# A gated scan and a binary feed-forward layer in float32: a new order of all engines, four more gate chunks in parts, one scan per chunk, shifts on GpSimd

### Which function is being tuned?

```python
# x: (8, 256, 128), INNER = 256, H = 512, all float32
h = x * rsqrt(mean(x * x) + eps) * w_norm
uv = einsum('bkd,ed->bke', h, W_in);  u, z = silu(uv[..., :256]), uv[..., 256:]
lam = sigmoid(einsum('bki,ji->bkj', u, W_dt) + b_dt)
s[t] = lam[t] * s[t-1] + (1 - lam[t]) * u[t]          # along each sequence of 256, from 0
y = einsum('bki,di->bkd', s * silu(z), W_out)
x1 = layernorm(x + (x + y))
f = gelu(einsum('bsd,hd->bsh', x1, binarize(w1)) + b1) # binarize: mean |w| of a row times sign(w)
out = layernorm(x1 + einsum('bsh,dh->bsd', f, binarize(w2)) + b2)
```

### Which lines change?

The gates of groups 0, 2 and 3 are made in parts (before: of group 2 alone). A chunk's two sequences are scanned in one instruction: the factor at the first position of each sequence is a zero written once. Eps enters the variance through three more values in the statistics that `bn_aggr` reads, so the additions of eps go. GpSimd makes the shifts of those LayerNorms that ScalarE applies, with two instructions each. ScalarE takes over the sums of squares of group 2 and the row scaling of groups 2 and 3. The warm-up matmuls have 64 columns instead of 128. All engines have new orders; DMAs in keep theirs.

```diff
-    squares_by_scalar = [3]
-    squares_by_vector = [0, 1, 2]
-    split_gate = {2}
+    SCANS = 1
+    squares_by_scalar = [2, 3]
+    squares_by_vector = [0, 1]
+    split_gate = {0, 2, 3}
...
+            for stats, eps in ((stats1, 4.0 * LN_EPS), (stats2, LN_EPS)):
+                nc.gpsimd.memset(stats[:, :, 6:8], 0.0)
+                nc.gpsimd.memset(stats[:, :, 8:9], D * eps).then_inc(eps_ready, 1)
+
+            nc.gpsimd.memset(lam_by_seq[:, :, :, :, 0:1], 0.0).then_inc(lam_started, 1)
...
+            def offset2(g, i):
+                a, b = PIECES[g][i]
+                nth_offset = offsets.index((2, g, i))
+                nc.gpsimd.tensor_scalar(neg2[:, g, a:b], mv2[:, g, a:b, 0], -1.0, None, ALU.mult).then_inc(negated, 1)
+                pool.wait_ge(negated, nth_offset + 1)
+                pool.wait_ge(rstd2_ready[g][i], 1)
+                nc.gpsimd.tensor_tensor(shift2[:, g, a:b], neg2[:, g, a:b], rstd2[:, g, a:b],
+                                        ALU.mult).then_inc(shift2_ready[g][i], 1)
...
             split_in(0)
+            split_in(1)
             halve_bdt()
-            split_in(1)
             x_high_first(0)
+            x_high_first(1)
             split_dt()
-            x_high_first(1)
-            sums_of_squares(3)
+            sums_of_squares(2)
             silu("u", 0, 0)
             silu("u", 0, 1)
+            sign_w1()
             silu("z", 0, 0)
-            sign_w2()
-            sign_w1()
+            scale_rows(2)
+            x_high(1)
             silu("z", 0, 1)
             gate(0, 1)
-            x_high(1)
+            x_high(2)
...
-                    nc.tensor.matmul(wide[0][:, 0:P], ones[:], ones[:], start=True, stop=True)
+                    nc.tensor.matmul(wide[0][:, 0:P // 2], ones[:], ones[:, 0:P // 2], start=True, stop=True)
...
-            project_gate(0, 1)
-            project_gate(0, 0)
+            project_gate_by_parts(0, 1)
             turn_x(2)
+            project_gate_by_parts(0, 0)
             project_in("u", 1, 0)
+            project_in("u", 2, 1)
             project_in("u", 1, 1)
+            project_in("u", 2, 0)
+            project_gate(1, 0)
+            project_gate(1, 1)
+            project_out(0)
+            project_gate_by_parts(2, 0)
...
-                for b in range(B):
-                    at = slice(b * SEQ, (b + 1) * SEQ)
-                    nc.vector.tensor_tensor_scan(s[:, g % 2, c, at], lam[:, g % 2, c, at], s[:, g % 2, c, at],
-                                                 0.0, ALU.mult, ALU.subtract).then_inc(scan_done[g][c], 1)
+                nc.vector.tensor_tensor_scan(s[:, g % 2, c], lam[:, g % 2, c], s[:, g % 2, c],
+                                             0.0, ALU.mult, ALU.subtract).then_inc(scan_done[g][c], 1)
...
-                    nc.vector.bn_aggr(mv2[:, g, j], stats2[:, g, j]).then_inc(var2_ready, 1)
-                dve.wait_ge(var2_ready, n + b - a)
-                nc.vector.tensor_scalar(vare2[:, g, a:b], mv2[:, g, a:b, 1], LN_EPS, None,
-                                        ALU.add).then_inc(vare2_ready[g][i], 1)
+                    nc.vector.bn_aggr(mv2[:, g, j], stats2[:, J * g + j]).then_inc(var2_ready, 1)
...
             mean_squares(0, 0, 2)
             mean_squares(0, 2, 4)
+            split_in_low(0)
+            split_in_low(1)
             scale_rows(0, 0, 2)
-            split_in_low(0)
             scale_rows(0, 2, 4)
             mean_squares(1)
             x_low_first(0)
-            split_in_low(1)
+            x_low_first(1)
             split_dt_low()
-            x_low_first(1)
             scale_rows(1)
-            mean_squares(2)
+            u_high(0, 0)
+            u_high(0, 1)
+            u_low(0, 0)
+            u_low(0, 1)
             sums_of_w2()
```

More of the change, by code:

```diff
@@ L28, in gated_scan_then_binary_ffn @@
     assert D == P and GT % SEQ == 0 and TOK % GT == 0
-    steps = [("u", 0, 0), ("u", 0, 1), ("z", 0, 0), ("z", 0, 1), ("l", 0, 1), ("l", 0, 0), ("u", 1, 0), ("u", 1, 1),
[4 rows of a table removed]
+    steps = [("u", 0, 0), ("u", 0, 1), ("z", 0, 0), ("z", 0, 1), ("l", 0, 1), ("l", 0, 0), ("u", 1, 0), ("u", 2, 1),
[4 rows of a table added]
     nth = {step: i for i, step in enumerate(steps)}
@@ L41, in gated_scan_then_binary_ffn @@
     PIECES = [[(0, 4)], [(0, 4)], [(0, 2), (2, 4)], [(0, 2), (2, 3), (3, 4)]]
-    STORES = [(0, [0]), (2, [0]), (1, [0]), (2, [1]), (3, [0]), (3, [2]), (3, [1])]
-    rows_order = [("s", 0, 0), ("a", 0, 0), ("s", 1, 0), ("s", 2, 0), ("y", 0, 0), ("s", 3, 0), ("y", 1, 0), ("y", 2,
-                  0), ("y", 2, 1), ("y", 3, 0), ("y", 3, 2), ("y", 3, 1)]
+    STORES = [(0, [0]), (1, [0]), (2, [0]), (2, [1]), (3, [0]), (3, [1]), (3, [2])]
+    rows_order = [("s", 0, 0), ("s", 1, 0), ("s", 2, 0), ("a", 0, 0), ("y", 0, 0), ("s", 3, 0), ("y", 1, 0), ("y", 2,
+                  0), ("y", 2, 1), ("y", 3, 0), ("y", 3, 1), ("y", 3, 2)]
     assert len(rows_order) == G + 1 + sum(len(p) for p in PIECES)
@@ L52, in gated_scan_then_binary_ffn, with emptied @@
     TURN_BANKS = 2
+    SCANS = 1
+    X1B = 1
     JH = J // 2
     HALF = JH * P
-    squares_by_scalar = [3]
-    squares_by_vector = [0, 1, 2]
-    split_gate = {2}
+    squares_by_scalar = [2, 3]
+    squares_by_vector = [0, 1]
+    split_gate = {0, 2, 3}
     WARM = 10
+    offsets = [(1, 0, 0), (1, 2, 0), (2, 0, 0), (2, 2, 0), (2, 2, 1)]
     def unit(kind, g, piece=0):
         return rows_order.index((kind, g, piece))
+    def emptied(n):
+        return n + 1
     def tiles_before(g, i):
@@ L135, in gated_scan_then_binary_ffn @@
         lam = sb("lam", [P, 2, C, GT])
+        lam_by_seq = lam[:].rearrange("p g c (b t) -> p g c b t", t=SEQ)
+        t_by_seq = t[:].rearrange("p g c (b t) -> p g c b t", t=SEQ)
         s = sb("s", [P, 2, C, GT])
@@ L138, in gated_scan_then_binary_ffn @@
         v1 = sb("v1", [P, G, J, D])
-        stats1 = sb("stats1", [P, G, J, 6])
-        stats2 = sb("stats2", [P, G, J, 6])
+        stats1 = sb("stats1", [P, G * J, 9])
+        stats2 = sb("stats2", [P, G * J, 9])
         mv1 = sb("mv1", [P, G, J, 2])
-        vare1 = sb("vare1", [P, G, J])
         rstd1 = sb("rstd1", [P, G, J])
         shift1 = sb("shift1", [P, G, J])
+        neg1 = sb("neg1", [P, G, J])
+        neg2 = sb("neg2", [P, G, J])
         x1 = sb("x1", [P, G, J, D])
@@ L151, in gated_scan_then_binary_ffn @@
         mv2 = sb("mv2", [P, G, J, 2])
-        vare2 = sb("vare2", [P, G, J])
         rstd2 = sb("rstd2", [P, G, J])
@@ L197, in gated_scan_then_binary_ffn @@
         var2_ready = sem("var2_ready")
-        vare1_ready = sem("vare1_ready")
-        vare2_ready = by_piece("vare2_ready")
+        eps_ready = sem("eps_ready")
+        negated = sem("negated")
+        lam_started = sem("lam_started")
         rstd1_ready = sem("rstd1_ready")
@@ L225, in of_kind @@
             return weights[:, i * INNER:(i + 1) * INNER]
-        def offset(dst, mean, rstd):
-            return nc.vector.scalar_tensor_tensor(out=dst, in0=mean, scalar=-1.0, in1=rstd, op0=ALU.mult, op1=ALU.mult)
         @block.sync
@@ L279, in inverse_deviation1, with offset1 @@
             def inverse_deviation1(g):
-                pool.wait_ge(vare1_ready, g + 1)
-                nc.gpsimd.tensor_tensor(rstd1[:, g], vare1[:, g], minus_half[:], ALU.pow).then_inc(rstd1_ready, 1)
+                pool.wait_ge(var1_ready, J * (g + 1))
+                nc.gpsimd.tensor_tensor(rstd1[:, g], mv1[:, g, :, 1], minus_half[:], ALU.pow).then_inc(rstd1_ready, 1)
             def inverse_deviation2(g, i):
                 a, b = PIECES[g][i]
-                pool.wait_ge(vare2_ready[g][i], 1)
-                nc.gpsimd.tensor_tensor(rstd2[:, g, a:b], vare2[:, g, a:b], minus_half[:, a:b],
+                pool.wait_ge(var2_ready, tiles_before(g, i) + b - a)
+                nc.gpsimd.tensor_tensor(rstd2[:, g, a:b], mv2[:, g, a:b, 1], minus_half[:, a:b],
                                         ALU.pow).then_inc(rstd2_ready[g][i], 1)
+            def offset1(g):
+                nth_offset = offsets.index((1, g, 0))
+                nc.gpsimd.tensor_scalar(neg1[:, g], mv1[:, g, :, 0], -1.0, None, ALU.mult).then_inc(negated, 1)
+                pool.wait_ge(negated, nth_offset + 1)
+                pool.wait_ge(rstd1_ready, g + 1)
+                nc.gpsimd.tensor_tensor(shift1[:, g], neg1[:, g], rstd1[:, g], ALU.mult).then_inc(shift1_ready[g], 1)
+            def offset2(g, i):
+                a, b = PIECES[g][i]
+                nth_offset = offsets.index((2, g, i))
+                nc.gpsimd.tensor_scalar(neg2[:, g, a:b], mv2[:, g, a:b, 0], -1.0, None, ALU.mult).then_inc(negated, 1)
+                pool.wait_ge(negated, nth_offset + 1)
+                pool.wait_ge(rstd2_ready[g][i], 1)
+                nc.gpsimd.tensor_tensor(shift2[:, g, a:b], neg2[:, g, a:b], rstd2[:, g, a:b],
+                                        ALU.mult).then_inc(shift2_ready[g][i], 1)
             inverse_rms(0, 0, 2)
@@ L291, in _ @@
```

(258 more changed lines are left out.)

### What does the profiler show before the change?

How to read it: one execution, slowest core, us unless ns; L and a number is a source line. 1 busy time by engine, 2 the same in 40 slices (tenths; PEclk the granted TensorE clock), 3 DMA queues, 4 the chain that set the end, 5 groups by cost and what they waited for, 6 DMA issues and landing times.

```text
span 69.7 us, 1267 instructions
## 1 busy us (share of the span) xinstructions
PE 63.2 (91%) x374; PEld 51.8 (74%) x374; DVE 57.4 (82%) x186; ACT 47.7 (68%) x93; POOL 16.1 (23%) x25
## 2 busy tenths in 40 slices
PE   4998999999999999999999999999999999999000
PEld 4993894468466988788759759988889998999000
DVE  0069992999999999999999999989975889198860
ACT  5135589999588934499999695589699427960400
POOL 4052509300000000610006207000514005304640
PEclk9999999999999999999999999999999999999995
DMA  0879999000000000000000000000000130008043
GB/s 0 220 152 346 305 337 258 0 0 0 5 9 0 0 0 0 0 5 0 0 0 0 0 0 9 0 0 0 0 0 0 43 112 9 0 0 226 4 121 101
DMA packets 7046, 3.95 MB, mean 57 GB/s; under 512 B 768, under 2 KB 6784, under 8 KB 7040
## 3 DMA queue, kind: packets, MB, share of 16 engines
q1 hardware_dynamic: 6752, 3.87, 19.5%
q10 hardware_dynamic: 288, 0.00, 0.2%
HBM read 2.82 MB, written 1.05 MB: 56 GB/s over the span
## 4 chain that ended last, share of the span: by engine, by line
PE 81%; DMA 5%; DVE 3%; SPq 3%; POOLq 1%; issue 1%; POOL 1%; DVEq 0%
PE rows L612 21%; PE wide L569 15%; PE rows L584 10%; PE wide L600 5%; PE wide L602 5%; DMA x_sb<-in_x 5%; PE wide L526 4%; PE wide L525 4%; PE wide L528 4%; PE turn L592 3%; PE turn L503 2%; PE wide L545 2%; PE wide L557 1%; PE wide L556 1%; PE wide L560 1%; DVE square L712 1%
## 5 line engine op out<-in xcount | busy, mean ns | idle before, releaser
L612 PE MATMUL rows<-bw2T,hid 128*128 128x128 f32 x128 | 15.1, 276 | 0.0
L612 PEld LDWEIGHTS rows<-bw2T,hid 128*128 128x128 f32 x128 | 14.8, 192 | 0.3
L344 ACT ACTIVATE hid<-wide,b_sb,alpha 128x512 f32<-128x512 f32 x16 | 11.6, 777 | 3.1 <-PE wide L602 3.1
L281 POOL TENSOR_TENSOR rstd<-vare,minus_half 128x4 f32<-128x4 f32 x4 | 5.2, 1306 | 28.7 <-DVE vare L807 28.7
L569 PE MATMUL wide<-u,wdt_sb 128*128 128x512 f32 x24 | 11.2, 595 | 0.1
L782 DVE TENSOR_TENSOR_SCAN s<-lam,s 128x256 f32<-128x256 f32 x16 | 9.9, 671 | 0.1
L286 POOL TENSOR_TENSOR rstd<-vare,minus_half 128x2 f32<-128x2 f32 (+2 forms) x7 | 5.4, 768 | 15.0 <-DVE vare L851 14.9
L584 PEld LDWEIGHTS rows<-wout_sb,z 128*128 128x128 f32 x64 | 7.7, 191 | 0.4 <-issue 0.2
L584 PE MATMUL rows<-wout_sb,z 128*128 128x128 f32 x64 | 7.8, 275 | 0.0
L344 ACT ACTIVATE t<-wide,half_bdt 128x512 f32<-128x512 f32 x8 | 5.5, 693 | 2.9 <-PE wide L560 1.8
L569 PEld LDWEIGHTS wide<-u,wdt_sb 128*128 128x128 f32 x24 | 4.5, 189 | 4.0 <-issue 3.2
(11 more groups left out here) (78 smaller groups left out, 120.1 us busy)
## 6 DMA issues: line engine op xcount, KB each, us to landing
x_sb<-in_x SPq DMA_DIRECT2D x3, 256.0 KB, 4.3
w_sb<-in_w SPq DMA_DIRECT2D x2, 256.0 KB, 5.4
out_y<-v SPq DMA_DIRECT2D x2, 256.0 KB, 2.5
out_y<-v SPq DMA_DIRECT2D x3, 128.0 KB, 1.8
x_sb<-in_x SPq DMA_DIRECT2D x2, 128.0 KB, 2.6
win_sb<-in_W_inT SPq DMA_DIRECT2D x2, 128.0 KB, 2.9
wdt_sb<-in_W_dtT SPq DMA_DIRECT2D x1, 256.0 KB, 4.0
w1T_sb<-in_w1T SPq DMA_DIRECT2D x1, 256.0 KB, 4.8
```

The source lines that it names most:

```text
L281: nc.gpsimd.tensor_tensor(rstd1[:, g], vare1[:, g], minus_half[:], ALU.pow).then_inc(rstd1_ready, 1)
L344: nc.scalar.activation(dst, wide[i % BANKS][:], func, **more).then_inc(chunk_taken, 1)
L612: last = nc.tensor.matmul(dst[:, j - a], hid[:, g % 2, c, j * P:(j + 1) * P], bw2T[:, c], start=(c == 0), stop=(c == HC - 1))
```

### What were the times without the change?

| what | value |
|---|---|
| median of 3 runs (lowest to highest) | 72.11 us (71.8 to 72.35) |
| profiled execution: time, span, mean granted TensorE clock | 71.53 us, 69.7 us, 0.985 |
| PE busy | 63.2 us (91%) |
| DVE busy | 57.4 us (82%) |
| ACT busy | 47.7 us (68%) |
| POOL busy | 16.1 us (23%) |
| 14 to 30 us: PE, DVE, ACT busy | 16.00, 15.83, 11.98 us |
| 30 to 45 us: PE, DVE, ACT busy | 15.00, 14.93, 12.71 us |
| 45 to 60 us: PE, DVE, ACT busy | 15.00, 12.35, 11.35 us |
| share of PE in the chain that ended last | 81% |

### What was expected?

It took TensorE to bound the kernel; about 1.25 us saved on gates and 0.17 us in the tail were balanced by the late start and waits, and the weighted half-rate risk tipped it to 72.8 us, range 71.0 to 74.9.

### Did it help?

Change in run time: +2.5%.

The changed kernel takes 73.93 us (median of 4 runs, 73.38 to 74.07) against 72.00 us: the ratio is 1.0248, with a 95% interval of 1.0181 to 1.0316. It is slower; whether by more than 2%, the interval leaves open. In the ratios of this document, runs more than 1.5% above the fastest of their kernel are left out. The profiled execution took 74.07 us with a span of 72.0 us, 2.3 us more than before.

A forecast was written before the change was run, and what follows sets the result against it.

The forecast's parts named there:

- TensorE bounds it, and the gates in parts save 1.25 us: TensorE's queue: four gate chunks change from float32, 1.72 us each, to six matmuls, 1.41 us; about 1.25 us goes.
- The first rows come 1.3 us late: Start, VectorE: both low parts of the input weights precede scaling, so first rows are scaled from about 6.45 us, not 5.11.
- The second group's projections start within 0.5 us of before: TensorE, after group 0's gates: shorter gates keep the second group's projections within 0.5 us of their earlier start.
- The warm-up ends near 3.3 us and TensorE idles over 3 us: Start, TensorE: the halved warm-up ends near 3.3 us, leaving over 3 us of idleness before the first transposes.
- The projections at half rate: Risk on TensorE after the warm-up: projections run at half rate, losing 1.5 to 2.5 us; one chance in three or more.
- 0.8 us of waits follows, because silus of group 1 come late: After the second group's projections start: some 0.8 us of waits, because silus of group 1 come late.
- The tail gains 0.17 us: Tail of the kernel: the addition of eps goes, saving 0.17 us.

### Why was the prediction right on the outcome and partly wrong on the reasons?

It said 72.8 us, slower; 73.93 us was measured. The main cause is two places in the new orders where TensorE comes to wait, each worth 1.4 us by the medians (1.1 and 1.4 by the ratios): VectorE makes the second low part of the input weights before it scales the first rows (this undone alone, 72.54 us), and GpSimd makes the shift that ScalarE's first LayerNorm needs (this undone alone, 72.53 us). With both undone the rest of the change is 0.85% faster than the kernel before (71.06 us, ratio 0.9915, 0.9883 to 0.9946). That the direction came out right is in part luck: the prediction's gains and losses balanced, and only the weighted risk of a half rate tipped it to slower, while what was measured is a late start that nothing absorbed and a wait of another origin. Point by point:

**TensorE bounds it, and the gates in parts save 1.25 us: right.** A chunk in parts takes 1.40 us in the trace after, for 1.72 us in float32. The saving is there: with the wide warm-up and both places mended, the second group's projections start 0.66 us earlier than before, behind two such chunks. In the changed kernel it was outweighed.

**The first rows come 1.3 us late: right, and the first projections later than said.** The scaling was put at 6.45 us and came at 6.52. Transposes and first projections moved by 1.4 us, where the prediction said about 1.

**The second group's projections start within 0.5 us of before: wrong.** They start 2.15 us later (16.97 us for 14.82). The prediction let the shorter gates of group 0 absorb the late start. But they save 0.64 us there, the first projections start 1.39 us late, and from their start to the gates it takes 1.40 us more, since they run at half cadence until 12.9 us. The sum had the half rate as a separate risk beside the late rows, when both delay the same queue.

**The warm-up ends near 3.3 us and TensorE idles over 3 us: wrong.** With half the columns it lasts as long as before, 4.53 us; twenty weight loads of it take 4.34 us in both kernels. TensorE then waits 1.6 us. **The projections at half rate: right, and its price of 1.5 to 2.5 us too high.** The granted clock stands at 1.00 from 0 to 14 us in the profiles of both kernels, so those rows do not show it; the cadence of 256-column matmuls does, 0.21 us, that is 256 columns at 1.2 GHz, and then 0.12 us, near the 0.107 us of 2.4 GHz. The Trainium skill's page "TensorE: Matmul & The Clock Gate" ("What's actually happening") says that "the default state is throttled, and activity releases the throttle"; the step in cadence after matmuls have run agrees with that, the granted clock in these rows does not. What the narrow warm-up costs was measured three times: 0.3 us on the kernel before, 0.45 us on the changed kernel with its two waits mended, and between 0 and 0.6 us, which four runs do not settle, on the changed kernel itself. In the profiled executions of these three pairs the second group's first projection came 0.97 to 1.01 us later with the narrow warm-up, and the span was 0.7 to 1.0 us longer. Why the medians show less stays open; the moment at which the cadence rises differs between executions.

**0.8 us of waits follows, because silus of group 1 come late: wrong.** One wait of 1.1 us came, at 33.4 us, from the shift on GpSimd, which the prediction counted only as relief for VectorE and whose own duration it put at nothing. That 0.8 us was said and 1.1 measured is chance. The timeline after, of GpSimd and then of what stood behind it:

```profile
27.71 1.82 POOL L294 TENSOR_TENSOR rstd<-mv,minus_half 128x4 f32<-128x4 f32 x1 [3.35 <-DVE mv L845]
29.62 0.93 POOL L304 TENSOR_SCALAR neg<-mv 128x4 f32<-128x4 f32 x1
30.64 0.94 POOL L307 TENSOR_TENSOR shift<-neg,rstd 128x4 f32<-128x4 f32 x1
...
43.54 0.23 POOL L304 TENSOR_SCALAR neg<-mv 128x4 f32<-128x4 f32 x1
43.85 0.20 POOL L307 TENSOR_TENSOR shift<-neg,rstd 128x4 f32<-128x4 f32 x1
```

```profile
31.61 0.88 ACT L418 ACTIVATE x<-v,shift,rstd 128x128 f32<-128x128 f32 x2 [1.74 <-POOL shift L307]
32.40 0.67 ACT L378 ACTIVATE t<-wide,half_bdt 128x512 f32<-128x512 f32 x1
...
33.20 0.69 DVE L815 SCALAR_TENSOR_TENSOR s<-t,u 128x512 f32<-128x512 f32 x1 [1.61 <-ACT t L378]
33.80 0.69 DVE L773 TENSOR_TENSOR hT_lo<-turn,hT_hi 128x512 fp32r<-128x512 f32 x1
...
34.55 0.50 PE L568 MATMUL wide<-hT_lo,win_hi 128*128 128x512 f32 x1 [1.10 <-DVE hT_lo L773]
```

This reads as one chain. The two GpSimd instructions of the shift take 0.93 and 0.94 us here, on four columns, and 0.23 and 0.20 us at 43.5 us. ScalarE's queue stands at the LayerNorm for 1.74 us; the tanh behind it comes late; VectorE stands at the drive that needs the tanh, 1.61 us; and the low part of group 3's x, which needs neither, stands behind the drive. TensorE needs that low part. With the one shift on VectorE, 0.15 us long, the same lines read:

```profile
30.27 0.15 DVE L848 SCALAR_TENSOR_TENSOR shift<-mv,rstd 128x4 f32<-128x4 f32 x1
...
30.46 0.88 ACT L417 ACTIVATE x<-v,shift,rstd 128x128 f32<-128x128 f32 x2 [0.69 <-DVE shift L848]
31.25 0.66 ACT L377 ACTIVATE t<-wide,half_bdt 128x512 f32<-128x512 f32 x1
...
32.65 0.68 DVE L772 TENSOR_TENSOR hT_lo<-turn,hT_hi 128x512 fp32r<-128x512 f32 x1
```

The low part starts 1.15 us earlier, and TensorE loses some 0.2 us there instead.

**The tail gains 0.17 us: right in sign, too small.** It is 0.66 us shorter in the trace. The removed addition of eps is some 0.17 us of that. The rest is the order on VectorE: the statistics of the last output tile start 0.44 us behind the last output matmul (68.02 us for 67.58), where before they started 0.92 us behind it (65.54 us for 64.62), after another tile's statistics and its addition of eps.

### What carries over to other kernels?

When a new order is laid out for several queues that run in sequence, follow for each queue the first instruction that can stand still (for a transfer, or for a slower engine) and list what stands behind it that does not need it: here both losses were a wait that another engine's work had to sit behind, and neither showed in the busy times, which were nearly unchanged on VectorE. A step of 0.15 us that is handed to a slower engine is not free because that engine is idle; what counts is when its result is first needed. And a change of many parts can be a sum of gains and losses of like size: mending two orders turned 2.5% slower into 0.85% faster.

### What did the runs show of the hardware that was not expected?

The same two GpSimd instructions on a 128x4 tile took four times as long at 29.6 and 30.6 us (0.93 and 0.94 us) as at 43.5 us (0.23 and 0.20 us). At 29.2 us VectorE began a 128x1024 multiplication of two SBUF tiles, 1.22 us, and at 30.4 us a scan, 1.22 us. The Trainium skill's page "SBUF — State Buffer" ("SBUF: two separate sides") says that a GpSimd instruction that reads SBUF and a VectorE instruction with two SBUF inputs share a pair of ports, which the one that starts first holds to its end: "the other fully blocks". The first instruction, which ends near VectorE's multiplication, agrees with that, and so does the second, which ends near the scan. A power on GpSimd does not: it ran from 40.30 to 41.33 us, across a subtraction of two SBUF tiles on VectorE (40.70 to 41.39 us), and neither was longer than usual. In the run with group 0's shift on VectorE, group 2's shift, still on GpSimd, met three two-input instructions in a row and lasted until the last of them was over. By the records the first of them began 0.01 us behind it, too little to say which came first:

```profile
42.81 2.43 POOL L307 TENSOR_TENSOR shift<-neg,rstd 128x4 f32<-128x4 f32 x1
42.82 0.69 DVE L814 SCALAR_TENSOR_TENSOR s<-t,u 128x512 f32<-128x512 f32 x1
43.42 0.69 DVE L868 TENSOR_TENSOR v<-x,b_sb 128x512 f32<-128x512 f32 x1
44.02 1.22 DVE L820 TENSOR_TENSOR_SCAN s<-lam,s 128x512 f32<-128x512 f32 x1
```

The same instruction took 2.42 to 2.43 us in all three kernels with group 0's shift on VectorE, and 0.20 us in the three with it on GpSimd, where it fell beside an instruction of VectorE that reads one of its inputs from PSUM. No run took away the two-input instructions alone, so that they are the cause is read from the coincidence, though a repeated one, and not shown.

A warm-up of ten float32 matmuls took 4.53 us with 64 columns and 4.64 us with 128. In the profiles the first projections after the narrow one ran at half cadence until 10.4 to 12.9 us in every kernel that had it. The changed kernel (12.9 us) and the one with only the shift moved (11.2 us) have the same instructions up to there on TensorE, so the moment varies from run to run; with the wide warm-up and early rows the cadence was full by 7.1 us in both traces that show it, and with late rows only from 10.5 us in one. How much of that spread belongs to the kernels and how much to the run stays open.
